# Both halves of x on one DMA queue, and no wait behind them, at the start of a conv-SSM-FFN kernel

**Profile.** One profiled execution on the slowest core, in us unless ns is written; L12 is line 12 of the kernel. 1 busy time (PEld: TensorE's weight loads), 2 busy tenths in 40 slices (PEclk: granted clock), 3 DMA queues, 4 the chain that ended last, 5 costly groups with the idle time before them and its releaser, 6 DMA issues.

```text
span 323.2 us, 5943 instructions
## 1 busy us (share of the span) xinstructions
PE 260.6 (81%) x2370; PEld 152.6 (47%) x2370; DVE 241.9 (75%) x190; ACT 219.1 (68%) x326; POOL 171.0 (53%) x103
## 2 busy tenths in 40 slices
PE   8898999998895344767797859767988987978893
PEld 3356777775541000334573446434867643345530
DVE  1169999970569899999999999999999832216731
ACT  1057877764477999999999999999974411334541
POOL 1170000000375999999999999999999600000000
PEclk9999999999998555597659875897599799999998
DMA  3500000000011000000000000000000000000001
GB/s 109 183 0 2 2 0 2 2 4 0 2 49 49 0 0 1 2 0 3 0 2 2 2 0 0 2 2 1 3 2 2 0 2 12 4 17 0 0 0 32
DMA packets 2506, 4.00 MB, mean 12 GB/s; under 512 B 687, under 2 KB 1712, under 8 KB 2480
## 3 DMA queue, kind: packets, MB, share of 16 engines
q1 hardware_dynamic: 2084, 3.31, 3.5%
q10 hardware_dynamic: 396, 0.33, 0.4%
HBM read 2.59 MB, written 0.26 MB: 9 GB/s over the span
## 4 chain that ended last, share of the span: by engine, by line
PE 41%; POOL 19%; DVE 17%; issue 13%; DMA 4%; ACT 3%; DVEq 0%; SPq 0%; ACTq 0%; POOLq 0%
POOL pool L449 19%; PE ps L994 10%; DVE pool L779 9%; PE ps L1004 5%; PE ps L1131 3%; PE ps L928 2%; DMA pool<-x_dram 2%; PE ps L1242 2%; PE ps L1311 2%; PE ps L1042 2%; PE ps L1098 2%; PE ps L1120 1%; DVE pool L274 1%; PE ps L1139 1%; PE ps L1076 1%
## 5 line engine op out<-in xcount | busy, mean ns | idle before, releaser
L779 DVE TENSOR_TENSOR_SCAN pool<-ps,pool 128x1024 f32<-128x1024 f32 x63 | 143.9, 2289 | 4.8 <-POOL pool L449 2.7
L449 POOL TENSOR_TENSOR pool<-pool 128x1024 f32<-128x1024 f32 x58 | 134.9, 2348 | 6.0 <-ACT pool L565 5.0
L1098 PE MATMUL ps<-pool,picks 96*128 96x512 bf16 x120 | 50.7, 517 | 39.5 <-DVE pool L779 39.4
L575 ACT ACTIVATE ps<-ps,a_cols 128x1020 f32<-128x1020 f32 x64 | 69.5, 1085 | 9.5 <-DVE pool L756 7.6
L565 ACT ACTIVATE pool<-ps 128x1024 f32<-128x1024 f32 x58 | 59.2, 1021 | 5.8 <-PE ps L1098 2.8
L512 ACT ACTIVATE pool<-ps 128x1024 f32<-128x1024 f32 x36 | 34.9, 1023 | 13.2 <-PE ps L994 13.2
L274 DVE TENSOR_TENSOR pool<-pool 128x2048 f32<-128x2048 f32 x18 | 40.1, 2285 | 0.9 <-ACT pool L493 0.9
L1120 PE MATMUL ps<-pool 128*32 128x112 f32 x1024 | 40.5, 297 | 0.0
L1120 PEld LDWEIGHTS ps<-pool 128*32 128x32 f32 x1024 | 31.5, 125 | 18.6 <-issue 18.5
L412 POOL MEMSET pool<- 128x4096 f32 x1 | 3.5, 3511 | 63.6 <-DVE tn L718 63.6
L1098 PEld LDWEIGHTS ps<-pool,picks 96*128 96x128 bf16 x120 | 8.0, 109 | 61.3 <-DVE pool L779 59.6
(11 more groups left out here) (165 smaller groups left out, 252.3 us busy)
## 6 DMA issues: line engine op xcount, KB each, us to landing
pool<-ssm_w_dram SPq DMA_DIRECT2D x1, 896.0 KB, 7.0
pool<-pool SPq DMA_DIRECT2D x12, 64.0 KB, 2.0
pool<-offset_w_dram SPq DMA_DIRECT2D x1, 576.0 KB, 6.9
cst<-const_dram SPq DMA_DIRECT2D x1, 426.0 KB, 3.1
pool<-conv_w_dram SPq DMA_DIRECT2D x1, 144.0 KB, 3.1
pool<-w_up_dram SPq DMA_DIRECT2D x2, 64.5 KB
pool<-x_dram SPq DMA_DIRECT2D x1, 128.0 KB
pool<-x_dram ACTq DMA_DIRECT2D x1, 128.0 KB
```

The lines of the kernel that those rows point to most:

```text
L449: pool_e.tensor_tensor(dbx[e % 3], bx, delta_wide[n % 2], ALU.mult).then_inc(pool_dbx_ready, 1)
L575: act.activation(decay[:, :, 1:HW], decay[:, :, 1:HW], ACT.Exp, scale=a_cols[:, PER * g + j:PER * g + j + 1]).then_inc(da_ready, 1)
L779: dve.tensor_tensor_scan(state[e % RING], slot(e), dbx[e % 3], 0.0, ALU.mult, ALU.add)\
L1098: ins = pe.matmul(slot(e)[:, column_half(c)], picks[:, j * 128:(j + 1) * 128], stack[0:96, g * SEQ + c * BANK:g * SEQ + (c + 1) * BANK], s ...
```

**Timings so far.**

- time, median of 3 runs: 325.19 us (325.05 to 331.17)
- the profiled execution: its own time: 325.05 us
- its span: 323.2 us
- mean granted TensorE clock: 0.864
- PE busy: 260.6 us, 81% of the span
- DVE busy: 241.9 us, 75%
- ACT busy: 219.1 us, 68%
- POOL busy: 171.0 us, 53%
- DMA, whole span: 4.00 MB, mean 12 GB/s

**Task.**

```python
def _gn(v, G=32, eps=1e-05):          # one group per channel
    g = v.reshape(B_, G, C_ // G, H_, W_)
    m = jnp.mean(g, axis=(2, 3, 4), keepdims=True)
    s = jnp.var(g, axis=(2, 3, 4), keepdims=True)
    return ((g - m) / jnp.sqrt(s + eps)).reshape(v.shape)

x = x + conv(_gn(x), offset_w, offset_b, weight, bias)   # x: (8, 32, 16, 16) f32
# conv: offsets = conv2d(x, offset_w, offset_b), 3x3, 18 channels;
#       x sampled bilinearly at the offset places; einsum with weight
t = _to_tokens(x)
t = t + _L1_attn_ref(_ln_t(t), ...)   # state-space layer
t = t + _L1_ffn_ref(_ln_t(t), ...)    # 33 steps, masks choose what runs
```

**Change tried.** SyncE issues both halves of x, then the offset weights, and all further loads without a wait. ScalarE no longer issues a load at its start.

```diff
-        def load_x(eng, half):
-
-            eng.dma_start(xq[:, half * HW:(half + 1) * HW], x[half]).then_inc(x_in, 16)
-
...
         @block.sync
         def _(sp):
-            load_x(sp, 0)
+            for half in range(HALVES):
+                sp.dma_start(xq[:, half * HW:(half + 1) * HW], x[half]).then_inc(x_in, 16)
             sp.dma_start(offw, offset_w).then_inc(offw_in, 16)
-            sp.wait_ge(x_in, 16 * HALVES)
             sp.dma_start(cst[:, :], const).then_inc(const_in, 16)
             sp.dma_start(convw, conv_w).then_inc(convw_in, 16)
             sp.dma_start(ssmw, ssm_w).then_inc(ssmw_in, 16)
...
-            load_x(act, 1)
             act.wait_ge(table_input, 1)
             bring_in(ACT.Sqrt, 1)
```

**Effect.** The kernel now needs 0.67% more time.

| | before | after |
|---|---|---|
| time, median | 325.16 us (323.40 to 331.43, 20 runs) | 327.26 us (325.15 to 333.39 and one of 464.08, 20 runs) |
| ratio after to before | | 1.0067, 95% interval 1.004 to 1.0095 |
| the profiled execution: time, span | 325.05, 323.2 us | 325.44, 323.6 us |

The change makes the kernel slower, by two thirds of a per cent (about 2.2 us) in this measurement; a second one, among the experiments, gave less. The executions vary by several us, so one trace cannot show all of it; what a trace shows well is the beginning. Disturbed executions (over 1.5% above the fastest of their kernel) are left out of every ratio, and of a disturbed trace only the beginning is read.

A forecast was written before the change was run, and what follows sets the result against it. Where the change acts, the kernel was taken as bound by its own start: waiting for x, offset weights and norm. An earlier offset convolution gave 325.19 - 0.6 = 324.6 us, 8 in 10 between 322.8 and 326.6.

The forecast's parts named there:

- x gates the offset convolution through the norm: Kernel start: x lands 6.26 us after issue, norm steps run from 7.02 to 9.46, offset convolution starts at 9.60.
- A queue is worked in order: Start, SyncE's queue: both halves of x go before the offset weights; x lands at 5 to 6 instead of 7.02 us.
- What comes behind in the queue should not delay x: Start, SyncE's queue: offset weights, constants, convolution and ssm weights queued after x add no delay to its landing.
- The move to one queue helps x: Start: second half of x moves from ScalarE's to SyncE's queue; x lands earlier, norm ends at about 7.5 to 8.5 us.
- the warm-ups, ending at 8.30, and the offset weights, at 8.5 to 9.2 us, gate the convolution: Before the offset convolution: these two waits set its start, 0.4 to 1.1 us earlier than 9.60.
- All that follows is unchanged: From the offset convolution on: its 7.98 us and the rest stay; earlier constants and ssm weights don't end the chain.
- The strongest way to the other side: Start and later: shared DMA engines delay offset weights to near 11.5 us, lower clocks follow; about 332 us, chance 0.04.

**Why the prediction was wrong.**

It said 324.6 us, a little faster, in a range to 326.6; measured were 327.26 us and a ratio of 1.0067 (1.004 to 1.0095).

**The main cause of the outcome is the removed wait.** With the wait removed alone the kernel is slower by 0.54% (0.26 to 0.81); with the second half of x moved alone, by 0.26% (0.0 to 0.5), not told apart from no difference. These two intervals overlap, so the times alone don't clear the move; the landing of x does. The released loads, 1.5 MB of them, use the DMA engines while x has not yet landed (busy share 1.06 instead of 0.26 between 6 and 7 us). In five traces of kernels without the wait x was ready at 7.52 to 7.78 us, in five with it at 7.02 to 7.44, on one queue or on two: 0.4 us later on average, and all that follows hangs on x. Most of it, 0.34 us, lies between the moment x's last row was moved and its landing, when the waiting engines are told (0.92 us instead of 0.58); what holds the landing back in that time the traces don't show. The wait had held off traffic that nobody needed early.

Step by step:

- *In the kernel before, x gates the offset convolution through the norm.* Right: in the trace nothing lies between the landing at 7.00 us, the norm and the start at 9.60.
- *A queue is worked in order, both halves of x go first and no longer share the DMA engines with the offset weights, so x lands at 5 to 6 us.* **This is the step that failed.** With both halves first and only the offset weights behind them x was ready at 7.13 us, with all the loads behind them at 7.6 us, and even with nothing else issued at 6.4 us. Alone it moved at 71 to 88 GB/s with a quarter of the DMA engines' time: the forecast had no figure for x's own time.
- *What comes behind in the queue should not delay x.* Failed with it: being first kept x's rows clear of the released loads, the last of them being moved at 6.69 instead of 6.60 us on average, but not its landing, and not clear of the offset weights, without which the last row was there at 5.90 us.
- *The move to one queue helps x.* Nothing of it was seen: with the wait in place x was ready at 7.02 to 7.44 us on two queues (four traces) and at 7.13 us on one. The Trainium skill says in "DMA: Bandwidth & Descriptors", section "Issuing engines are not separate DMA queues", that whoever issues them, DMAs run on the same 16 engines and interleave, so that a second issuer saves issue time only. These traces agree: the second half was issued at 0.74 us on the second queue and at 1.5 us behind the first half, and x landed no earlier for it.
- *Then the warm-ups, ending at 8.30, and the offset weights, at 8.5 to 9.2 us, gate the convolution, and it starts 0.4 to 1.1 us earlier.* Their own times were nearly right, 8.66 and 8.8 us, but they gated nothing: x still did, and the start moved from 9.60 to 10.18 us, 0.6 us later.
- *All that follows is unchanged, the convolution's 7.98 us first.* Right in the profiled execution that was set beside the one before: the instruction behind the convolution came 0.59 us later, as the start did. In a second execution of the changed kernel those matmuls took 9.67 us.
- *The strongest way to the other side: transfers issued at once share the DMA engines, offset weights at 11.5, lower clocks, 332 us.* The sharing was the right mechanism, but it hit x's landing, by 0.4 us, and not the offset weights (8.8 us). With this kernel's own rows in hand, a quarter of the DMA time used just ahead of x's landing was a sign that the wait kept something free.

**The part that is not fully explained.** x's delay is worth 0.4 us, about 0.13%; the measured loss is 0.67%, and was 0.22% (-0.15 to 0.59) in a second measurement. One thing was seen that adds to it: in some executions the warm-ups end early (at 7.3 instead of 8.3 to 8.9 us), a later x then leaves TensorE idle for about 3 us, and its granted clock falls to 1.2 GHz under the offset convolution, which takes 9.67 instead of 7.97 us. Of the four traces without the wait and with 20 or 26 warm-ups, two had it; of the four with the wait, or with x alone first, and 20 warm-ups, none. With the DMAs of before and only 16 warm-ups, which widens the gap to 3.47 us, it came too. The Trainium skill describes the like in "TensorE: Matmul & The Clock Gate", section "HAM oscillation — how this bites in real kernels": a wait for data lets the clock fall, and the next matmuls start slow. These traces agree, with 9.67 us behind gaps of 2.92 to 3.47 us. If half of the changed kernel's executions had it, the two together would make 0.4 + 0.5 x 1.7 = 1.3 us, 0.4%: an estimate from very few traces.

That the fall makes up the rest of the loss is not shown: with six more warm-ups in the gap the changed kernel was still at 1.0053 (1.001 to 1.0096). Nor is it shown that all of the loss comes in at the start: with 36 warm-ups, behind which x is hidden, the changed kernel was at 1.0062 and the kernel before at 1.0024, with intervals that overlap but in the direction of a cost elsewhere. How often the fall happens could not be counted, as one execution of each kernel was traced, and two of the changed one. What else the early loads may cost stays open, and so does whether the move to one queue costs anything.

**What to carry to other kernels.**

A wait that holds back loads which nobody needs yet can be doing work: it keeps the DMA engines free until the transfer that gates the start has landed. Before removing it, look at the DMA busy share up to that landing, and not only up to the transfer's last row. Price the transfer by how fast it moves alone; a busy share of a quarter while it is alone says that something besides its place in the queue limits it. And where warm-up matmuls bridge a wait for data, look at the idle gap between their end and the first real matmul in more than one execution: a later arrival of half a microsecond can turn into two by way of the clock.

**What the runs showed of the hardware.**

- Two loads of 128 KB in rows of 1 KB, alone on the DMA engines near the program's start, moved at 71 to 88 GB/s with a busy share of 0.20 to 0.25; a load in rows of 4.6 KB reached 378 GB/s at 0.96. For the same share the rates are close.
- From a load's last row to its landing it took 0.51 to 0.73 us where the loads behind it waited (five traces), and 0.85 to 0.98 us where 1.5 MB more were queued behind it (five traces).
- The same 20 warm-up matmuls took between 5.90 and 7.46 us in different executions: the first came 0.43 us apart, the last 0.22, and the change from the one to the other came at different times.
- After 2.92, 3.06 and 3.47 us of idle TensorE the same 18 matmuls took 9.67 us, with a granted clock of 0.57 to 0.58 between 11 and 15 us; after gaps of 0.46 to 2.18 us they took 7.97 to 8.00 us, at a granted clock of 1.00.
